# First GEMM of a routed transformer layer by Strassen products, with the bias written into PSUM by ScalarE

**Profile.** The page is one execution under the profiler, slowest core; times in us unless marked ns, Lnnn a source line. Parts: engine busy times, 40 slices in busy tenths (PEclk is TensorE's granted clock), DMA queues, the critical chain, the costliest instruction groups (busy, mean ns, idle before and its releaser), DMA issues.

```text
span 1267.4 us, 18880 instructions
## 1 busy us (share of the span) xinstructions
PE 1234.5 (97%) x6960; PEld 1076.1 (85%) x6960; DVE 886.1 (70%) x1117; ACT 506.8 (40%) x823; POOL 462.6 (36%) x202
## 2 busy tenths in 40 slices
PE   7989999999999999999989999999999999999997
PEld 6868888888887888888868879999999999888886
DVE  3686875866758477777784569999888888444442
ACT  3443333232233144544453245555455555422220
POOL 3333333233348243343444442232222223544442
PEclk9999999999999999999999999999999999999999
DMA  8576465565644111111113243315233240342331
GB/s 279 190 234 216 169 199 199 175 209 198 234 174 168 54 54 64 50 50 66 50 50 117 100 166 133 134 67 200 81 120 118 83 157 11 115 155 95 99 99 66
DMA packets 50127, 164.72 MB, mean 130 GB/s; under 512 B 5392, under 2 KB 5520, under 8 KB 50064
## 3 DMA queue, kind: packets, MB, share of 16 engines
q1 hardware_dynamic: 41856, 133.96, 30.7%
q10 hardware_dynamic: 5712, 20.97, 4.1%
q0 software_dynamic: 2496, 8.91, 2.1%
HBM read 126.08 MB, written 37.75 MB: 129 GB/s over the span
## 4 chain that ended last, share of the span: by engine, by line
PE 84%; DVE 10%; issue 3%; ACT 2%; DMA 0%; POOL 0%; SPq 0%; DVEq 0%; POOLq 0%; ACTq 0%
PE psum L432 28%; PE psum L433 27%; PE psum L434 27%; PE psum L595 1%; DVE plain L1546 1%; DVE split L1775 1%; DVE split L1574 1%; DVE plain L1558 1%; ACT split L982 1%; DVE plain L1386 0%; DVE plain L1427 0%; DVE plain L1406 0%; DVE split L1391 0%; DVE small L1425 0%; DVE split L1697 0%
## 5 line engine op out<-in xcount | busy, mean ns | idle before, releaser
L432 PE MATMUL psum<-split 128*128 128x512 f32 (+3 forms) x1936 | 660.8, 341 | 14.5 <-DVE plain L1406 4.8
L434 PE MATMUL psum<-split 128*128 128x512 f32 (+3 forms) x1936 | 649.9, 336 | 0.0
L433 PE MATMUL psum<-split 128*128 128x512 f32 (+3 forms) x1936 | 649.8, 336 | 0.0
L432 PEld LDWEIGHTS psum<-split 128*128 128x128 f32 x1936 | 368.5, 190 | 62.3 <-issue 10.6
L434 PEld LDWEIGHTS psum<-split 128*128 128x128 f32 x1936 | 368.6, 190 | 37.5
L433 PEld LDWEIGHTS psum<-split 128*128 128x128 f32 x1936 | 369.1, 191 | 33.1
L1230 POOL TENSOR_TENSOR split<-plain,split 128x1024 fp32r<-128x1024 f32 x60 | 148.3, 2481 | 109.7 <-ACT split L857 61.4
L1237 POOL TENSOR_TENSOR plain<-plain 128x1024 f32<-128x1024 f32 x32 | 109.0, 3407 | 214.5 <-ACT plain L878 206.9
L1345 POOL TENSOR_TENSOR split<-ffn_raw,split 128x1024 fp32r<-128x1024 f32 x30 | 76.0, 2533 | 233.8 <-ACT split L1131 233.8
L1813 DVE TENSOR_TENSOR m_parts<-plain,m_parts 128x512 fp32r<-128x512 f32 x32 | 68.7, 2154 | 84.6 <-ACT m_parts L1160 84.6
L1355 POOL TENSOR_TENSOR split<-down_raw,split 128x1024 fp32r<-128x1024 f32 x32 | 77.8, 2432 | 87.0 <-ACT split L1169 87.0
(11 more groups left out here) (135 smaller groups left out, 1290.1 us busy)
## 6 DMA issues: line engine op xcount, KB each, us to landing
plain<-wstream SPq DMA_DIRECT2D x60, 512.0 KB, 3.5
ffn_raw<-wstream SPq DMA_DIRECT2D x30, 1024.0 KB, 6.6
plain<-x_t SPq DMA_DIRECT2D x64, 256.0 KB, 2.7
plain<-x_rows SPq DMA_DIRECT2D x32, 512.0 KB, 5.3
out<-plain SPq DMA_DIRECT2D x32, 512.0 KB, 4.1
down_raw<-wstream SPq DMA_DIRECT2D x32, 512.0 KB, 3.4
y_middle<-plain ACTq DMA_DIRECT2D x16, 512.0 KB, 2.8
y_first<-plain ACTq DMA_DIRECT2D x8, 512.0 KB, 5.9
```

What stands on the lines that cost most here:

```text
L432: nc.tensor.matmul(out_ap, w_hl[0], x_hl[0], start=start, stop=False, skip_group_check=True)
L433: nc.tensor.matmul(out_ap, w_hl[0], x_hl[1], start=False, stop=False, skip_group_check=True)
L434: return nc.tensor.matmul(out_ap, w_hl[1], x_hl[0], start=False, stop=stop, skip_group_check=True)
```

**Timings so far.**

- median of three runs: 1269.66 us (1269.54 to 1270.24)
- the profiled execution, its own time: 1269.73 us
- its span, first to last instruction: 1267.4 us
- TensorE busy: 1234.5 us, 97%
- DVE, ScalarE, GpSimd busy: 886.1, 506.8 and 462.6 us
- granted TensorE clock, mean over the span: 0.997

**Computes.**

```python
q_emb = relu(q @ W3 + b3)                                   # q: (8, 512)
y = relu(((512 * x + sum(x, axis=1)) * q_emb) @ W2 + b2)     # x: (8, 512, 1024), W2: (1024, 1024)
scores = y @ w_router                                       # top 64 of the 512 rows of each batch
sel = y[b, sort(top_k(scores, 64))]                         # 512 rows in all
processed = transformer_layer(sel)                          # attention with 16 heads, feed-forward of 4096
y[b, idx] = sigmoid(s) * processed + (1 - sigmoid(s)) * sel
out = x + y
```

**Change tried.** W2 is cut into four 512x512 blocks, and two row tiles of a batch form a pair. The first batch stays as it was, 4 tiles of 48 matmuls. The other 28 tiles become 14 pairs, each of seven products of 128x512x512 (4 chunks by 3 matmuls, 84 for a pair) on four PSUM banks, with products that add to a bank that others have written. Four sums of x blocks for each pair are made on DVE, three sums of W2 blocks once, with a fourth written over the second block of the upper half. ScalarE writes the bias into two banks of a pair ahead of its products (`seed`), scales x in place of DVE (`x_mods`), and copies partial results out of PSUM; DVE adds the rest of them. The parts of x go through a ring of eight slots, made one pair ahead. The rows of x are added to y by an accumulating DMA that GpSimd issues, in place of a GpSimd addition. The top-64 search runs in one pass over six batches and a second over two, in place of four passes over two.

```diff
+def quarter(Q, side, half):
+    b, p = Q // 2 + 1, Q % 2
+    home = x_groups[GROUP_HOME[b][half]].rearrange("p (k n) -> p k n", k=4)
+    j = 2 * p + side
+    return home[:, :, j * P:(j + 1) * P]
+def part_source(Q, i):
+    return (s1, quarter(Q, 1, 0), quarter(Q, 0, 0), quarter(Q, 0, 1), quarter(Q, 1, 1), s4, s1)[i]
...
+    PRODUCT_W = (W_T1, W_T3, W_B11, W_B21, W_BT, W_B22, W_T2)
+    def product(Pn, i):
+        c = 3 * (Pn % 2)
+        b = (c, c + 1, c + 2, 6, c + 1, c, c + 2)[i]
+        first = i < 4
+        pe.wait_ge(x_lo, KC + PRODUCTS * Pn + i + 1)
+        if Pn == 0 and i in (0, 1, 4, 6):
+            pe.wait_ge(t_lo, {0: 2, 1: 4, 4: 8, 6: 6}[i])
+        if i in (0, 2):
+            pe.wait_ge(y_seed, 2 * Pn + (1 if i == 0 else 2))
+        if i == 1:
+            if Pn == 0:
+                pe.wait_ge(y_copy, 1)
+            elif Pn == 1:
+                pe.wait_ge(y_copy, 3)
+            else:
+                pe.wait_ge(y_part, 4 * (Pn - 2) + 3)
+        if i == 3:
+            if Pn == 0:
+                pe.wait_ge(y_copy, TT)
+            else:
+                pe.wait_ge(y_copy, TT + 3 * (Pn - 1) + 2)
+        if i == 4:
+            pe.wait_ge(y_part, 4 * Pn + 1)
+        if i == 6:
+            pe.wait_ge(y_part, 4 * Pn + 2)
+        part = part_slot(PRODUCTS * Pn + i)
+        wt = PRODUCT_W[i]
+        for k in range(4):
+            last = three(bank(b), (part[:, k, 0, :], part[:, k, 1, :]), (wt[:, k, 0, :], wt[:, k, 1, :]),
+                         k == 0 and i in (1, 3), k == 3)
+        last.then_inc(x_used, 1)
...
+    def x_mods(b, kcs):
         for kc in kcs:
+            act.wait_ge(x_mean, 2 * (b - 1) + kc // 4 + 1)
+            nc.scalar.activation(x_chunk(b, kc), x_chunk(b, kc), ACT.Identity, bias=vs[:, b % 2, kc:kc + 1],
+                                 scale=qe[:, kc, b:b + 1]).then_inc(x_mod, 1)
+    def part_hi(Q, i):
+        n = PRODUCTS * Q + i
+        act.wait_ge(x_mod, KC * (Q // 2 + 2))
+        if i in (0, 1, 5, 6):
+            act.wait_ge(x_mix, 4 * Q + {0: 1, 1: 2, 6: 3, 5: 4}[i])
+        if n < SLOTS:
+            act.wait_ge(y_mm, n // 2 + 1)
+        else:
+            act.wait_ge(x_used, n - SLOTS + 1)
+        nc.scalar.activation(part_slot(n)[:, :, 0, :], part_source(Q, i), ACT.Copy).then_inc(x_hi, 1)
...
+    def first_out(s):
+        act.wait_ge(bias_mix, s + 1)
+        nc.scalar.activation(z_tile(s), z_tile(s), ACT.Relu).then_inc(y_relu, 1)
+        y_store(s)
+    def seed(Pn):
+        c = 3 * (Pn % 2)
+        if Pn < 2:
+            act.wait_ge(y_copy, 1 if Pn == 0 else 3)
+        else:
+            act.wait_ge(y_part, 4 * (Pn - 2) + 3)
+        act.wait_ge(bias_ok, 1)
+        nc.scalar.activation(bank(c), bias_step, ACT.Copy).then_inc(y_seed, 1)
+        if Pn < 2:
+            act.wait_ge(y_copy, 2 if Pn == 0 else 3)
+        else:
+            act.wait_ge(y_part, 4 * (Pn - 2) + 4)
+        nc.scalar.activation(bank(c + 2), bias_first, ACT.Copy).then_inc(y_seed, 1)
+    def copy_c(Pn):
+        act.wait_ge(x_used, PRODUCTS * Pn + 2)
+        s = 4 + 2 * Pn
+        for u in (s, s + 1):
+            act.wait_ge(d_out[u % 4], 16 * (u // 4))
+        nc.scalar.activation(z_tile(s + 1)[:, 512:D], bank(3 * (Pn % 2)), ACT.Copy).then_inc(y_copy, 1)
+    def copy_a(Pn):
+        act.wait_ge(x_used, PRODUCTS * Pn + 4)
+        nc.scalar.activation(z_tile(4 + 2 * Pn)[:, 0:512], bank(6), ACT.Copy).then_inc(y_copy, 1)
+    def copy_b(Pn):
+        act.wait_ge(x_used, PRODUCTS * Pn + 7)
+        b = 3 * (Pn % 2) + 2
+        nc.scalar.activation(z_pairs[Pn % 2][:, 512:1536].rearrange("p (x n) -> p x n", x=2),
+                             psum[:, b:b + 1, :].broadcast_to([P, 2, 512]), ACT.Copy).then_inc(y_copy, 1)
+    def y_out(Pn):
+        for side in range(2):
+            s = 4 + 2 * Pn + side
+            act.wait_ge(y_part, 4 * Pn + 3 + side)
+            if side == 0:
+                act.wait_ge(y_part, 4 * Pn + 3)
+            nc.scalar.activation(z_tile(s), z_tile(s), ACT.Relu).then_inc(y_relu, 1)
+        for side in range(2):
+            y_store(4 + 2 * Pn + side)
...
+    for Pn in range(PAIRS):
+        b = Pn // 2 + 1
+        for i in range(PRODUCTS):
+            if i == 0 and Pn > 0:
+                copy_b(Pn - 1)
+            if i == 0 and Pn % 2 == 1 and b + 1 < BATCH:
+                x_mods(b + 1, range(4, KC))
+            if Pn < PAIRS - 1:
+                part_hi(Pn + 1, i)
+            if i == 1 and Pn > 0:
+                y_out(Pn - 1)
+                if Pn < PAIRS - 1:
+                    seed(Pn + 1)
+            if i == 2:
+                copy_c(Pn)
+            if i == 4:
+                copy_a(Pn)
+            if Pn % 2 == 1 and b + 2 < BATCH or Pn == 0:
+                e = b + 2 if Pn > 0 else b + 1
+                if i == 3:
+                    x_sums(e, (0, 1))
+                if i == 4:
+                    x_sums(e, (2, 3))
+                if i == 5:
+                    x_mods(e, (0, 1))
+                if i == 6:
+                    x_mods(e, (2, 3))
+            if Pn % 2 == 0 and b + 1 < BATCH:
+                if i == 5:
+                    x_sums(b + 1, (4, 5))
+                if i == 6:
+                    x_sums(b + 1, (6, 7))
...
-    def x_plus_y(b, j):
-        t = b * TT + j
-        pool.wait_ge(y_relu, t + 1)
-        pool.wait_ge(d_x[j], 16 * b + 16)
-        nc.gpsimd.tensor_tensor(xrow[:, j, :], xrow[:, j, :], y[:, j % 2, :], ALU.add).then_inc(out_row, 1)
+    def x_plus_y(s):
+        b, j = tile_of(s)
+        pool.wait_ge(y_score, s + 1)
+        pool.wait_ge(d_y[s % 4], 16 * (s // 4) + 16)
+        pool.dma_start(z_tile(s), x_rows[bass.ds((b * TT + j) * P, P), :], accum_op=ALU.add).then_inc(d_x[s % 4], 16)
...
+    def first_rows(s):
+        dve.wait_ge(y_mm, s + 1)
+        if s == 0:
+            dve.wait_ge(t_lo, 4)
+            dve.wait_ge(t_sum, 6)
+        if s == 2:
+            dve.wait_ge(t_sum, 8)
+        both = bias_first.rearrange("p (a n) -> p a n", a=1).broadcast_to([P, 2, 512])
+        z = z_tile(s)
+        nc.vector.tensor_tensor(z.rearrange("p (x n) -> p x n", x=2), psum[:, 2 * s:2 * s + 2, :], both,
+                                ALU.add).then_inc(y_copy, 1)
+        dve.wait_ge(y_copy, s + 1)
+        nc.vector.tensor_tensor(z[:, 512:D], z[:, 512:D], bias_step, ALU.add).then_inc(bias_mix, 1)
...
+    def sum_s1(Q):
+        dve.wait_ge(x_mod, KC * (Q // 2 + 2))
+        after(dve, x_lo, KC + PRODUCTS * Q)
+        nc.vector.tensor_tensor(s1, quarter(Q, 1, 0), quarter(Q, 1, 1), ALU.add).then_inc(x_mix, 1)
+    def sum_s3(Q):
+        dve.wait_ge(x_mix, 4 * Q + 1)
+        nc.vector.tensor_tensor(quarter(Q, 1, 0), quarter(Q, 0, 0), quarter(Q, 1, 0), ALU.subtract).then_inc(x_mix, 1)
+    def sum_s2(Q):
+        dve.wait_ge(x_lo, KC + PRODUCTS * Q + 1)
+        nc.vector.tensor_tensor(s1, s1, quarter(Q, 0, 0), ALU.subtract).then_inc(x_mix, 1)
+    def sum_s4(Q):
+        dve.wait_ge(x_mix, 4 * Q + 3)
+        nc.vector.tensor_tensor(s4, quarter(Q, 0, 1), s1, ALU.subtract).then_inc(x_mix, 1)
+    def part_lo(Q, i):
+        n = PRODUCTS * Q + i
+        dve.wait_ge(x_hi, KC + n + 1)
+        part = part_slot(n)
+        nc.vector.tensor_tensor(part[:, :, 1, :], part_source(Q, i), as_f32(part[:, :, 0, :]),
+                                ALU.subtract).then_inc(x_lo, 1)
+    def y_v(Pn):
+        dve.wait_ge(y_copy, TT + 3 * Pn + 1)
+        z = z_tile(5 + 2 * Pn)[:, 512:D]
+        nc.vector.tensor_tensor(z, z, bank(3 * (Pn % 2) + 1), ALU.add).then_inc(y_part, 1)
+    def y_11(Pn):
+        dve.wait_ge(y_copy, TT + 3 * Pn + 2)
+        z = z_tile(4 + 2 * Pn)[:, 0:512]
+        nc.vector.tensor_tensor(z, z, bank(3 * (Pn % 2) + 2), ALU.add).then_inc(y_part, 1)
+    def y_rest(Pn):
+        dve.wait_ge(y_copy, TT + 3 * Pn + 3)
+        c = 3 * (Pn % 2)
+        z = z_pairs[Pn % 2][:, 512:1536]
+        nc.vector.tensor_tensor(z, z, pair(c), ALU.add).then_inc(y_part, 1)
+        dve.wait_ge(y_part, 4 * Pn + 1)
+        z = z_tile(5 + 2 * Pn)[:, 512:D]
+        nc.vector.tensor_tensor(z, z, bank(c + 2), ALU.add).then_inc(y_part, 1)
...
+    bias_parts()
+    combo_sum(0)
+    combo_sum(1)
+    x_means(1, 0)
+    combo_lo(0)
+    combo_lo(1)
+    combo_sum(2)
+    combo_sum(3)
+    x_means(1, 1)
+    combo_lo(2)
+    combo_sum(4)
+    combo_lo(3)
+    combo_sum(5)
+    combo_lo(4)
+    combo_lo(5)
+    combo_sum(6)
+    combo_sum(7)
...
+    first_rows(0)
+    sum_s1(0)
+    part_lo(0, 0)
+    sum_s3(0)
+    first_rows(1)
+    part_lo(0, 1)
+    sum_s2(0)
+    first_rows(2)
+    part_lo(0, 2)
+    sum_s4(0)
+    part_lo(0, 3)
+    score(0)
+    part_lo(0, 4)
+    part_lo(0, 5)
+    first_rows(3)
+    score(1)
+    score(2)
+    part_lo(0, 6)
+    score(3)
+    for Pn in range(PAIRS):
+        b, Q = Pn // 2 + 1, Pn + 1
+        for i in range(PRODUCTS):
+            if i == 0:
+                if Pn % 2 == 1 and b + 1 < BATCH:
+                    x_means(b + 1, 1)
```

(147 more changed lines are left out.)

663 lines of the change are left out of this document (388 added, 275 removed).

**After the run.** Slower: a run takes 5.4% more time than it did.

The changed kernel takes 1338.14 us (1336.82 to 1339.06, four runs) against 1269.95 us in the runs beside it: a ratio of 1.0536, interval 1.0518 to 1.0554. It is 68 us slower where about 20 us less were forecast. Its profiled execution took 1336.82 us, with a span of 1335.0 us, TensorE busy for 1223.7 us and a mean granted clock of 0.965.

The account below looks back on a forecast made before the run. TensorE was taken to bound the first stage, with DVE and ScalarE keeping up. -37.5 (matmuls) + 6 (fifth-product waits) + 8 (hand-over) + 3 (end of stage) = -20.5 us, so about 1249 us, range 1235 to 1264.

Parts of the forecast that it names:

- what the change removes: First stage: 12 of 96 matmuls fewer in each of 14 pairs, 168 x 0.223 = 37.5 us off the path.
- Fewer matmuls shorten the kernel one for one, as long as the other engines keep up: First stage: TensorE, busy for all 50 us of a settled window, bounds it; each matmul removed saves 0.223 us.
- the other engines judged by their sums: Each pair: DVE's some 13 us and ScalarE's about 16 us both fit into 18.7 us, ScalarE barely.
- this wait: Fifth product of a pair, behind a ScalarE copy and DVE addition: about 1 us on half the pairs, 6 us in all.
- The hand-over from the first batch: Start of the pairs: fourteen DVE weight operations, then three additions ahead of the fourth product, 8 us more than 4.8 before.
- The strongest way to the other side: ScalarE's copy waits for earlier output; a slow accumulating DMA costs each pair 3 us or more, 1275 us or above.
- The end of the stage: Last pair and after: three weight buffers in place of five and more routing there, 3 us more.

**Why the prediction was wrong.**

**The cause.** The seven-product scheme does take 168 matmuls out of the first stage, but in each of its pairs the fifth product needs a ScalarE copy and then a DVE addition, and both stand behind other work in their queues. TensorE waited 53.3 us for that addition, where the longest wait in the first 440 us of the kernel before was 4.8 us, and after nearly every pause its clock stood at the lower level for a while. A settled pair took 24.05 us where its 84 matmuls need 84 x 0.227 = 19.1 us, and where two tiles took 22.5 us before. Shown by order alone: with the same instructions, and the copies and additions for the fifth and the seventh product ahead of the rest, a settled pair took 20.3 us, and with two DMAs and a score of the first batch moved ahead as well the kernel took 1296.2 us in place of 1338.1: 42 of the 68 us.

**Right: what the change removes.** 12 matmuls a pair at 0.223 us, 37.5 us, was the right size for the work. The price is slightly low: 224 matmuls in 50 us counts four small ones and those cut by the window's ends, and the trace of before has them 0.227 us apart (starts at 369.09, 369.32, 369.54 and 369.77 us), as the changed kernel has between its waits; that makes 38.1 us. "Fewer matmuls shorten the kernel one for one, as long as the other engines keep up" could not show, for its condition failed.

**The step that failed: the other engines judged by their sums.** The prediction added ScalarE's operations of a pair to 16 us and DVE's to 13, set them against 18.7 us and concluded that both fit. The sums are near what the trace shows (ScalarE 17.5 us in an odd and 11.8 in an even pair, 14.6 on average, DVE 12.5), and neither engine is the limit: TensorE waits while ScalarE is 61% busy. What counts is the chain through both queues: ScalarE copies the last pair's banks, DVE adds them and makes a sum, ScalarE makes a part of it, DVE a second sum, ScalarE the next part, and then relus, stores and bias writes come before the copy, and a part, a score and a sum before the addition. In an odd pair the copy came 11.5 us and the addition 13.9 us behind the start of the pair, and the fifth product is due after 10.9. The prediction saw this wait and priced it at about 1 us in half the pairs, 6 us in all; it is 2.6 us in most even and 3.7 us in most odd pairs (numbered from 0), 38.4 us in all outside the first pair.

The Trainium skill, "PSUM — Partial Sum Buffer", section "Engine vs sequencer instructions", says that the queues of ScalarE and VectorE are strictly first in, first out, and that matmuls keep program order. The trace agrees: ScalarE stood idle for 1.41 us at the head of its queue while the copy behind it was ready.

**A term that the sum lacked: the clock.** Before, the granted clock was 1.00 in every window of 50 us from 100 to 350 us; in the settled windows of the changed kernel it was 0.93. Behind each of the twelve pauses of 2.6 us or more ahead of a fifth product, most of its matmuls started 0.43 us apart in place of 0.227, and in a settled pair it took 4.4 us in place of 2.7: 1.7 us more. With 12 idle matmuls put into that pause in nine pairs, the granted clock of the settled windows was 1.00, the fifth product took 2.9 us and the kernel 1324.1 us, 14 us less; 9 x 1.5 is 13.5. So in these pairs the lower clock came with the pause and not with the work. The two rates fit the two levels, 1.2 and 2.4 GHz.

The Trainium skill, "TensorE: Matmul & The Clock Gate", section "What's actually happening", says that the default state is throttled and that activity releases it; the trace agrees, with 0.43 us a matmul behind these pauses and 0.227 us in the products without one.

**The hand-over from the first batch, put at 8 us, cost about 29** up to the fifth product of the second pair. TensorE stood for 14.9 us behind the first batch, from 63.5 to 78.42 us, where it had stood for 4.8. Until 68.78 us DVE had operations on combined weights ahead of the first tile's addition; that was foreseen. But the wait ended only with ScalarE's first bias write:

```profile
68.78 1.22 DVE L1669 TENSOR_TENSOR plain<-psum,plain 128x1024 f32<-128x1024 f32 x1
...
76.16 1.06 ACT L1024 ACTIVATE plain<-plain 128x1024 f32<-128x1024 f32 x1 [1.18 <-DVE plain L1672]
...
77.67 0.60 ACT L1035 ACTIVATE psum<-plain 128x512 f32<-128x512 f32 x1 [0.46 <-ACT plain L1024]
```

Its bank was free at 70.0 us and the low part of the first product was made at 73.7; the bias write stood in ScalarE's queue behind the second tile's relu. About 4 us of this wait are again the order of a queue (its own move was not tried; with the bias writes left out and their places in the queue kept, the wait was 14.9 us as well). So it is partly luck that the 8 us come near the 9.1 by which the first pair starts later. Not foreseen either was a second wait of 14.9 us within the first pair. ScalarE's copy there may not overwrite the first tiles of y until these have been stored, and GpSimd issued the DMAs that add x to them only behind its last two weight parts:

```profile
84.49 5.21 POOL L1515 TENSOR_TENSOR w_b_then_t<-plain,w_b_then_t 128x1024 fp32r<-128x1024 f32 x2 [38.27 <-ACT w_b_then_t L1010]
89.65 1.12 POOL L1483 DMA_DIRECT2D plain<-x_rows  x1
```

These are rows of GpSimd in the changed kernel's trace; ScalarE's copy then waited 7.9 us for the store. In the kernel with reordered pairs, those two DMAs issued ahead of the weight parts, and a score moved ahead for them, took TensorE's wait in the first pair from 16.2 to 7.6 us and the kernel from 1308.6 to 1296.2 us.

**The strongest way to the other side was the wrong one.** It was that a slow adding DMA would hold up every pair. The DMA took 6.8 us to landing, and ScalarE's copy waited for a store in one pair only, the first (7.9 us); with the copies and additions moved ahead it did so in two more, for 1.0 us each. The size named for it, 3 us or more in each pair and 1275 us or above, came true for another reason. The chance given to a slower kernel, 7%, hung on that DMA and not on the order of the queues.

**The end of the stage, put at 3 us, was 18.5 net:** 19.6 us more from the fifth product of the twelfth pair to the first matmul of V, where TensorE waits for the index search (4.2 us) and for gathered angles (9.4 us) and has a granted clock of 0.90, and 1.1 us less in V itself.

**What stays open.** The best order tried is still 26.6 us above the kernel before. Its trace places most of that: 14.8 us of waiting behind the first batch, 7.6 us in the first pair, 8.2 us in five odd pairs, and an end of the stage that grew from 75.0 to 85.6 us as the pairs got faster, where TensorE waits 11.8 us for indices and 9.1 us for gathered angles. In four of the five odd pairs ScalarE had stood about 3 us for a load of x before that pair's copies, which the changed kernel, with its slower pairs, did not show. Whether an earlier load, another order of the search or an earlier first bias write would give these back was not tried.

**What to carry to other kernels.**

When a change hands results back between products, don't compare the busy times of the engines with the time of a step: write down, for each wait of the bottleneck, what stands ahead of its releaser in each in-order queue, and count until it is due. Put the operations that the bottleneck waits for ahead of those that only have to be done some time in the step. Look in the trace at what the clock does behind a pause of TensorE (here the lower level took 1.7 us more behind each pause of 2.6 in the settled pairs), and look at what each won microsecond meets next: here the seventh product, then loads of x, and then the search at the end of the stage.

**What the runs showed of the hardware that was not expected.**

- A kernel got faster by doing more: 108 unused matmuls in the pauses, 14 us less.
- Pauses of the same size were not always followed by the lower clock. Behind 2.64 or 2.65 us the fifth product took 4.1 to 4.4 us in the changed kernel each time. In the kernel with matmuls put into nine pauses, a later pause of 2.64 us was followed by 2.8 us; in the one with the copies and additions for the fifth and the seventh product moved ahead, a pause of 2.39 us by 4.4; with two DMAs and a score of the first batch moved ahead as well, a pause of 2.71 us by 2.8. What makes the difference was not examined.
- One score on DVE, begun at 87.36 us in the changed kernel while GpSimd worked on its last two weight parts (84.49 to 89.70 us), took 3.42 us where the others take 1.22. In the kernel with those two DMAs moved ahead, GpSimd began these parts at 83.91 us, and there another operation of DVE, begun at 85.37, took 4.15 us where the same operation of the first three tiles took 0.69. GpSimd's part in that was not tried by itself.
